# Scaling the attention probabilities by their inverse row sums on GpSimd instead of VectorE

### What is the reference?

```python
# attention (heads of 32 channels)
scores = einsum('bqhd,bkhd->bhqk', q, k) * scale + 2 * adj[:, None]
scores = where(any(scores != 0, axis=-1), scores, -inf)
p = nan_to_num(softmax(scores, axis=-1))
x = layernorm(x + einsum('bhqk,bkhd->bqhd', p, v) @ Wo.T + bo)
# graph attention, twice
m_left, m_right = h @ W_left.T, h @ W_right.T
u = h @ m_left.T / temper * triu(adj) + h @ m_right.T / temper * triu(adj, 1).T
e = exp(u) * adj
ctx = e / (sum(e, axis=2) + 1e-10) @ (h @ W_lin.T + b_lin)
h = relu(layer_norm(ctx, ln_a, ln_b))
# end
x = layernorm(x + h)
```

### What was edited?

The four multiplications of each pair leave VectorE's step N, which keeps the two short instructions that make the factor. GpSimd gets a step N of its own, which waits for the factor and does the same four multiplications, and its list gets six such steps.

```diff
             "pool": [
-                ("affine",), ("residual",), ("e", 0), ("ctx", 0), ("keep",), ("e", 1), ("O",), ("ctx", 1), ("AT",),
+                ("affine",), ("residual",), ("N", 0), ("N", 1), ("e", 0), ("ctx", 0), ("N", 2), ("keep",), ("N", 3), ("N", 4), ("N", 5), ("e", 1), ("O",),
+                ("ctx", 1), ("AT",),
             ],
...
                         dve.scalar_tensor_tensor(out=rsum[:, hs, :], in0=asum[:, hs, :], scalar=0.0,
                                                  in1=rsum[:, hs, :], op0=ALU.not_equal,
                                                  op1=ALU.mult).then_inc(s_rn, 1)
-                        dve.wait_ge(s_rn, at(ta, PAIRS, g + 1))
-                        for i in range(2):
-                            for n in range(NT):
-                                p = prob[:, g % 2, i, n, :]
-                                ins = dve.tensor_scalar(p, p, rsum[:, 2 * g + i, n:n + 1], None, ALU.mult)
-                            ins.then_inc(s_norm, 1)
...
+                    if name == "N":
+                        g, = arg
+                        wait_apart(pool, s_rn, at(ta, PAIRS, g + 1))
+                        for i in range(2):
+                            for n in range(NT):
+                                p = prob[:, g % 2, i, n, :]
+                                ins = pool.tensor_scalar(p, p, rsum[:, 2 * g + i, n:n + 1], None, ALU.mult)
+                            ins.then_inc(s_norm, 1)
```

### What does the profiler show before the change?

The page is one execution under the profiler, slowest core; times in us unless marked ns, Lnnn a source line. Parts: engine busy times, 40 slices in busy tenths (PEclk is TensorE's granted clock), DMA queues, the critical chain, the costliest instruction groups (busy, mean ns, idle before and its releaser), DMA issues.

```text
span 2389.3 us, 51109 instructions
## 1 busy us (share of the span) xinstructions
PE 2227.3 (93%) x15030; PEld 2064.0 (86%) x15030; DVE 1698.1 (71%) x5479; ACT 1473.6 (62%) x4831; POOL 397.7 (17%) x620
## 2 busy tenths in 40 slices
PE   5899999999999999999999999999999999999985
PEld 5788888988888988888988888988888988888985
DVE  4577777777777777777777777777777777777673
ACT  4566755666755666755666755666755666755562
POOL 0010121110121110121110121110121110121111
PEclk8899999999999999999999999999999999999998
DMA  5112222112222111222111222111222112222110
GB/s 164 45 38 48 64 64 57 43 43 49 64 64 57 43 44 47 64 64 57 42 45 47 64 64 57 44 42 48 64 64 57 43 43 48 64 64 57 34 31 14
DMA packets 132681, 128.43 MB, mean 54 GB/s; under 512 B 22052, under 2 KB 132648, under 8 KB 132648
## 3 DMA queue, kind: packets, MB, share of 16 engines
q1 hardware_dynamic: 132648, 128.03, 21.6%
HBM read 39.86 MB, written 12.58 MB: 22 GB/s over the span
## 4 chain that ended last, share of the span: by engine, by line
PE 84%; DVE 8%; issue 3%; ACT 2%; SPq 1%; DMA 1%; POOL 0%; DVEq 0%; POOLq 0%; ACTq 0%
PE bank L428 10%; PE bank L443 9%; PE bank L438 8%; PE bank L439 8%; PE bank L430 8%; PE bank L429 8%; PE bank L540 6%; PE bank L561 5%; PE bank L557 4%; PE bank L558 4%; PE bank L447 4%; PE bank L525 4%; PE bank L600 2%; DVE stat_b L998 1%; PE bank L651 1%
## 5 line engine op out<-in xcount | busy, mean ns | idle before, releaser
L724 ACT ACTIVATE prob<-prob,nmax 128x256 f32<-128x256 f32 x768 | 382.5, 504 | 0.0
L735 ACT ACTIVATE qk_part<-bank 128x512 fp32r<-128x512 f32 x384 | 207.9, 593 | 225.2 <-PE bank L540 137.2
L719 ACT ACTIVATE junk<-prob 128x256 bf16<-128x256 f32 x768 | 312.1, 414 | 1.3 <-DVE nmax L897 1.3
L1082 POOL TENSOR_TENSOR ex<-ex,adjT 128x256 f32<-128x256 f32 x128 | 91.6, 738 | 1323.0 <-ACT ex L797 1323.0
L897 DVE CUSTOM_DVE_ANT_0 prob<-bank,adj_in 128x256 f32<-128x256 f32 x768 | 279.1, 420 | 44.3 <-PE bank L525 31.7
L920 DVE TENSOR_TENSOR qk_part<-bank,qk_part 128x512 fp32r<-128x512 f32 x384 | 245.4, 680 | 84.5 <-ACT qk_part L735 84.2
L438 PE MATMUL bank<-h_hi,w_hi 128*128 128x256 f32 x1152 | 290.4, 281 | 1.8 <-ACT h_hi L775 1.4
L439 PE MATMUL bank<-h_hi,w_lo 128*128 128x256 f32 x1152 | 289.9, 281 | 0.0
L540 PE MATMUL bank<-ident,prob 128*128 128x128 f32 x1536 | 214.8, 283 | 70.2 <-DVE qk_part L920 69.9
L698 ACT ACTIVATE qk_part<-bank 128x512 fp32r<-128x512 f32 x96 | 57.4, 598 | 332.4 <-DMA stack<-qk_part 228.0
L540 PEld LDWEIGHTS bank<-ident,prob 128*128 128x128 f32 x1536 | 180.2, 145 | 87.4 <-issue 84.0
(11 more groups left out here) (136 smaller groups left out, 5889.5 us busy)
## 6 DMA issues: line engine op xcount, KB each, us to landing
stack<-qk_part SPq DMA_DIRECT2D x1152, 64.0 KB, 2.0
xin<-in_x_dram SPq DMA_DIRECT2D x32, 384.0 KB, 3.9
x<-in_x_dram SPq DMA_DIRECT2D x32, 384.0 KB, 3.1
out_dram<-cz SPq DMA_DIRECT2D x32, 384.0 KB, 2.4
adj_in<-in_adj_dram SPq DMA_DIRECT2D x32, 256.0 KB, 2.7
prob<-in_L_gnn_Wq_dram SPq DMA_DIRECT2D x3, 192.0 KB, 2.6
prob<-in_L_gnn_Wk_dram SPq DMA_DIRECT2D x3, 192.0 KB, 3.9
prob<-in_L_gnn_Wv_dram SPq DMA_DIRECT2D x3, 192.0 KB, 4.5
```

The source lines that it names most:

```text
L719: act.activation(junk[:, n, :], prob[:, g % 2, h % 2, n, :], ACT.Abs, accum_out=asum[:, h, n:n + 1]).then_inc(s_abs, 1)
L724: act.activation(p, p, ACT.Exp, bias=nmax[:, h, n:n + 1], scale=-1.0, accum_out=esum[:, h, n:n + 1]).then_inc(s_exp, 1)
```

### How long did it take before?

| | |
|---|---|
| time, median of 3 runs | 2389.32 us (2389.29 to 2391.68) |
| profiled execution: own time, span | 2390.98 us, 2389.3 us |
| mean granted TensorE clock | 0.975 |
| TensorE matmuls busy | 2227.3 us, 93% |
| VectorE busy | 1698.1 us, 71% |
| ScalarE busy | 1473.6 us, 62% |
| GpSimd busy | 397.7 us, 17% |
| chain that ended last | PE 84%, DVE 8%, issue 3%, ACT 2% |

### What did the forecast say?

The prediction took TensorE to bound the kernel, busy 93% of the span. It added 31 turns times 1.5 us of context delay, 47 us, to 2389 for 2436 us, range 2412 to 2475.

### What happened to the run time?

Slower: a run takes 10.6% more time than it did.

| | before | after |
|---|---|---|
| time, median | 2390.37 us (4 runs) | 2643.65 us (4 runs, 2642.34 to 2647.92) |
| ratio after to before | | 1.1062, 95% interval 1.1043 to 1.1082 |
| span of the profiled execution | 2389.3 us | 2646.1 us |
| TensorE matmuls busy | 2227.3 us | 2335.5 us |
| span less TensorE busy | 162.0 us | 310.6 us |

The kernel is 253 us slower. The two spans differ by 257 us, and that comes in two parts: TensorE stands idle 148.6 us more, and it is busy 108.2 us more with the same 15030 matmuls. The second part is its clock, which is granted at one of two levels, full (1.00) or half (0.50). Laid over each other, the trace's clock records and matmuls have TensorE busy at the half level for 93.6 us before and 305.9 us after; at half speed the difference costs 106 us (an estimate from these two).

What follows compares the result with a forecast made beforehand.

Steps and rivals of the forecast that it cites:

- TensorE bounds the kernel, and VectorE's freed time recovers next to nothing: TensorE is busy 93% of the span; taking 220 us of scalings off VectorE recovers at most 10.5 us.
- The product with adjT stands behind the scaling of pair 1 in GpSimd's queue and makes the context of graph layer 0 late: In GpSimd's list the product starts 2.6 to 3.1 us late, and the context matmul 1.4 to 1.8 us late.
- step 3: On GpSimd, one 256-column scaling takes about 0.4 us, estimated from copies; four with the factor's read take 1.5 to 1.9 us.
- 1.1 us of the delay absorbed on the way: Between product and context, about 1.1 us is absorbed, since the second l_hi copy had waited 1.18 us for TensorE.
- The rival of a two-input product's cost: On GpSimd, a scaling costs 738 ns, giving about 2.7 us a turn and 2473 us; no separate chance given.
- 31 turns times the delay is the sum: Over 31 turns with both phases, 1.5 us each adds 47 us to 2389, giving 2436 us.
- The other pairs have over 2 us between factors and transposes: Pairs other than pair 1 have over 2 us between their factors and their transposes in the timeline of one turn.

### Why was the prediction wrong?

The direction and the path of the delay held, the size did not: 2436 us was forecast with a range to 2475, and 2643.65 measured, where the kernel before took 2390.37. Two terms failed, the cost of one scaling on GpSimd and TensorE's clock, which the sum did not have.

1. **"TensorE bounds the kernel, and VectorE's freed time recovers next to nothing": right.** VectorE went from 1698.1 to 1478.4 us busy, and TensorE's main old wait, for the split of pair 0's transposes, stayed (69.9 us before, 65.1 after). (The 220 us that it put beside "768 scalings of 350 ns" are busy time, in which instructions in a row overlap; 768 times 350 ns would be 269.)
2. **"The product with adjT stands behind the scaling of pair 1 in GpSimd's queue and makes the context of graph layer 0 late": right, and it is the main cause of the measured outcome.** That wait of TensorE went from 10.5 to 119.4 us. With GpSimd's list changed in one place, the product ahead of the scaling of pair 1, the wait was 10.5 us again and the kernel took 2453.41 us: 190 of the 253 us hang on that order. It is that dear only at the price of a multiplication on GpSimd (step 3). The forecast had 1.1 us of the delay absorbed on the way and nothing taken back behind the context. That was about right: from the start of the product to the context it was 4.58 us before and 3.34 after, 1.24 less, and the 1.90 us wait behind the context was 1.90 again.
3. **"One scaling takes about 0.4 us on GpSimd, as its copies do": this step failed.** It took 929 ns. Four of them took 3.62 us where 1.5 to 1.9 were forecast, and the context started 3.5 us a turn late instead of 1.5. The fault was to price a multiplication by copies: with a copy in place of each scaling, GpSimd took 401 ns and the kernel 2417.64 us; with a constant as the factor, 850 ns and 2576.32 us. Even at the cost assumed, 2436 was 18 us too high: with copies the context waited 1.3 us a turn longer and not 1.5, and the clock gave 16 us back. The rival of a two-input product's cost (738 ns, 2473 us) was also too low in both numbers. The Trainium skill, "GPSIMD Engine Reference", section "4.1 Engine selection", calls one-input elementwise work on GpSimd roughly line-rate; the copy, at 401 ns beside VectorE's 350 for a scaling, is in keeping with that, the multiplication isn't, at 2.7 times the 350 ns. The Trainium skill, the same page, section "8. Key points", has VectorE about twice as fast on elementwise work, nearer to the measured 2.7 (3.2 for four in a row).
4. **"31 turns times the delay is the sum": this step failed too, as it left out the clock.** TensorE's busy time rose by 108.2 us for the same matmuls, of which 106 is the half clock (estimated from its 93.6 and 305.9 us of work at that level). In the turn looked at, the granted clock fell to 0.50 in the 3.81 us wait and was there for over 10 us. The term does not follow the wait at the context in order: with a wait of 1.6 us (copies) TensorE was busy 16 us less than before; with 2.0 us (half of pair 1 ahead of the product) 60 us more; with 3.5 us (constant factor) 71 us more; with 3.8 us 53 us more where pair 1 alone was moved, and 108 in the full change. The last two have the same wait at the context, so that wait alone doesn't set the term. Nor do the waits at the later pairs by a fall of their own, since in the turn looked at the clock was 1.00 across them. In three successive turns of the changed kernel the clock stayed low around the context for about 10, 14 and 7 us behind the same 3.8 us wait, and for about 7 us a turn with pair 1 alone moved. One run of that last kernel took 2583.40 us at a mean clock of 0.920 where the others took about 2550 at 0.945. What decides how long the clock stays low was not isolated.
5. **"The other pairs have over 2 us between factors and transposes": true, and too little.** Four scalings took 3.6 us, and TensorE waited for GpSimd at pairs 3, 4 and 5, 0.66, 0.17 and 0.63 us in one turn and 54.7 us in all. At the cost assumed they would have fitted, and with copies these waits came to 1.2 us.

The 257 us between the two spans is then about 109 us of added waiting at the context, 55 us of waiting for GpSimd, 108 us more of busy time, nearly all of it the slower clock, less about 15 us of smaller waits that went away. That a busier GpSimd slows VectorE can be left out for VectorE's two largest groups: with GpSimd at 1097 instead of 398 us busy, VectorE's score instruction took 419 ns (420 before) and its split 682 (680 before).

### What carries over to other kernels?

Before work is moved to an idle engine, price it there by rows of the same operation, not by copies: here a 128x256 multiplication by a column took 929 ns on GpSimd, where a copy took 401 and VectorE 350 for the multiplication. Then look at what stands behind it in that engine's list: six moved steps cost 253 us, and giving one older step its place ahead of them returned 190. A new wait of several microseconds on a TensorE that was near its full clock should be forecast with a second term for the clock, which in the four kernels here whose context waited 2.0 to 3.8 us was between half of the added idle time and nearly three quarters of it. With the wait at 1.6 us the term had the other sign, 16 us less.

### What was not expected of the hardware?

- On GpSimd, for 128x256 fp32 in memory: copy 401 ns, product of two tensors 727 to 738, product with a constant 850, product with a column 929, with VectorE idle beside it as well. A multiplication with one tensor input took longer than one with two.
- TensorE's clock does not follow the amount of idle time in a simple way. With copies in place of the scalings TensorE was idle 38.5 us more than before and its mean clock was higher, 0.983 against 0.975: the clock fell behind the context in 7 of 31 turns instead of 17, though the context waited 1.6 us a turn instead of 0.3. With the product put ahead of pair 1's scaling, one turn ran at full clock from the context to the transposes of pair 2, as its windows row (PEclk is the third number from the end) has it:

```profile
1234.00:1244.00 10.00, 7.80 (x57) 7.06 (x56) 6.00 (x24) 7.43 (x24) 5.55 (x7) 1.00 0.20 59
```

  In the next turn of that kernel the clock was at 0.50 for about three microseconds behind the same wait of 1.90 us.
